# Small attentions with heads in 64-row halves, joint exponentials and maxima on bank pairs, and trial masks inside VectorE's operation

## The edit

Heads lie in two 64-row halves of the query and key buffers (48 rows of parts, row 48 the maximum), two in each half at places `j`, so a matmul of one half uses 48 or 49 rows. A slot or a trial is a pair of heads, one in each half, in a pair of banks. One ring of three pairs holds slots and trials alternately; each slot is followed by one trial. ScalarE takes one exponential over both banks, VectorE one maximum over both for tiles off the diagonal; on the diagonal VectorE adds the mask in the reducing operation, one for each bank, and the trial's mask matmul is gone. The score's mask is two matmuls of 64 rows a head instead of one of 128. Exponentials are weighed two steps behind, with a ring of four. A unit has 24 slots (26 with the null key's two). The layer-1 attention (`stage_attend_pairs`) already has this form of masked reduction; it isn't changed. `stage_attend` loses its branches for heads of 64 channels.

```diff
+    G, J, OUT_ROWS = 4, 2, 32
+    MAX_ROW = 48
...
+        self.keys = SEQ + 2 * null
+        self.first_key = 66 * null
+        shape = (HEADS // self.G, self.J, 2, 6 * width, BATCH)
+        self.q = nc.dram_tensor(f"{tag}_q_parts", (*shape, SEQ), BF16, kind="Internal").ap()
+        self.k = nc.dram_tensor(f"{tag}_k_parts", (*shape, self.keys), BF16, kind="Internal").ap()
...
+        self.q_sb = [s.sb(f"{tag}_q{i}", [P, J, 2, GRP], BF16) for i in range(2)]
+        self.k_sb = [s.sb(f"{tag}_k{i}", [P, J, SEQ + self.first_key], BF16) for i in range(2)]
...
+    LAG, E_RING, RING, DELAY = 2, 4, 3, 5
...
+        trials += [("max", j, t, part) for t in range(half * HT, (half + 1) * HT) for part in range(half + 1) for j in range(J)]
+        trials += [("null", half)] * h.null
+        trials += [("turn", half)]
...
+    own_at = {n: [m] for n, m in enumerate(asked[NSLOT - DELAY:])}
+    own_at[DELAY] = [turn_at[1]]
+    next_at = {n + DELAY: [m] for n, m in enumerate(asked[:NSLOT - DELAY])}
+    next_at[turn_at[0] + DELAY + 1].insert(0, turn_at[0])
...
+    order = []
+    for n in range(NSLOT):
+        order += [("slot", n)] + [("own", m) for m in own_at.get(n, ())] + [("next", m) for m in next_at.get(n, ())]
+    L = len(order)
+    pair_of_slot = {n: r % RING for r, (kind, n) in enumerate(order) if kind == "slot"}
+    pair_of_trial = {m: r % RING for r, (kind, m) in enumerate(order) if kind != "slot"}
+
+    def user_before(r, is_last):
+
+        return next((order[x % L], x < 0) for x in range(r - 1, r - 2 * L, -1)
+                    if x % L % RING == r % RING and not (is_last and x >= 0 and order[x][0] == "next"))
...
+        pairs = [s.ps(f"{tag}_pair{i}", [P, 2, GRP]) for i in range(RING)]
+        po = [s.ps(f"{tag}_po{half}", [P, GRP]) for half in range(2)]
...
+        def wait_free(eng, user, u):
+
+            (kind, n), earlier_unit = user
+            if kind == "slot":
+                eng.wait_ge(exp_done, NSLOT + (u - earlier_unit) * NSLOT + n + 1)
+            else:
+                of_unit = u + (kind == "next") - earlier_unit
+                eng.wait_ge(trial_read, 2 * NT + of_unit * NT + nth[n] + 1)
...
+                for x in range(2):
+                    for dst, src, length in ((q[b][head_rows(x, MAX_ROW), :, :, :].rearrange("r j y n -> r j (y n)"), h.q, SEQ),
+                                             (k[b][head_rows(x, MAX_ROW), :, KEYS - 2 * h.null:], h.k, h.keys)):
+                        got = src[bass.ds(i, 1), :, x, :, b, :].rearrange("a j r n -> r (a j) n")
+                        sp.dma_start(dst, got).then_inc(qk_in[b], 16)
...
+                sp.wait_ge(trial_read, 2 * NT + NT * (2 * i + b) + nth[turn_at[half]] + 1)
+                for x in range(2):
+                    for j in range(J):
+                        at = (x * J + j) * HT
+                        dst = q[b][64 * x + MAX_ROW:64 * x + MAX_ROW + 1, j, half, :]
+                        sp.dma_start(dst, max_rows[half][at:at + HT, :]).then_inc(max_in[half], 16)
...
-                    lhs = q[b][0:lead, 0, t // HT, g, t % HT * P:(t % HT + 1) * P]
-                    lo, hi = part * GRP, min((part + 1) * GRP, (t + 1) * P)
-                    diag = hi == (t + 1) * P
-                    ins = nc.tensor.matmul(bank[:, 0:hi - lo], lhs, k[b][0:lead, 0, g, lo:hi], start=True, stop=not diag)
-                    if diag:
-                        ins = nc.tensor.matmul(bank[:, t * P - lo:hi - lo], ident_b[:, :], above_b[:, :], start=False, stop=True)
...
+                    for x in range(2):
+                        rows = head_rows(x, MAX_ROW)
+                        ins = nc.tensor.matmul(pair[:, x, 0:hi - lo], q[b][rows, j, t // HT, t % HT * P:(t % HT + 1) * P],
+                                               k[b][rows, j, KEYS + lo:KEYS + hi], start=True, stop=True)
...
-                    for m in range(NT):
-                        ins = nc.tensor.matmul(bank[:, lo - first:], k[b][0:terms[m], m, g, t * P:(t + 1) * P],
-                                               q[b][0:terms[m], m, half, g, lo - first:], start=m == 0, stop=m == NT - 1 and not diag)
-                    if diag:
-                        ins = nc.tensor.matmul(bank[:, lo - first:lo - first + P], ident_b[:, :], below_b[:, :], start=False, stop=True)
...
+                    lo = first_query(st)
+                    diag = t >= half * HT
+                    for x in range(2):
+                        rows = head_rows(x, ROWS)
+                        ins = nc.tensor.matmul(pair[:, x, lo:], k[b][rows, j, KEYS + t * P:KEYS + (t + 1) * P], q[b][rows, j, half, lo:],
+                                               start=True, stop=not diag)
+                    for half_of in range(2) if diag else ():
+                        for x in range(2):
+                            rows = head_rows(x, 64)
+                            ins = nc.tensor.matmul(pair[:, x, lo:lo + P], halves_b[rows, 0, half_of, :], halves_b[rows, 1, half_of, :],
+                                                   start=False, stop=half_of == 1)
...
+                    wait_free(pe, before_slot[after is None][n], u)
                     score(i, b, n)
-                    for item in follow:
+                    for item in trials_at(n, (i, b), after):
+                        wait_free(pe, before_trial[after is None][item[2]], u)
...
-                    nc.scalar.activation(e[st % E_RING][:, g, lo:], ps[n % RING][:, lo:], ACT.Exp, scale=scale).then_inc(exp_done, 1)
...
+                        nc.scalar.activation(e[e_at[st]][:, 2 * j:2 * j + 2, lo:], got[:, :, lo:], ACT.Exp, scale=scale).then_inc(exp_done, 1)
...
-                    nc.vector.tensor_reduce(out=dst, in_=bank[:, 0:hi], op=ALU.max, axis=AX.X, negate=True).then_inc(trial_read, 1)
...
+                if kind == "max" and on_diagonal(m):
+                    j, t, part = of
+                    lo, hi = trial_keys(m)
+                    nc.vector.memset(mark[:, 10 + m:11 + m], 0.0)
+                    for x in range(2):
+                        ins = nc.vector.tensor_tensor_reduce(
+                            out=unused[:, at, x, 0:hi - lo], in0=pair[:, x, 0:hi - lo], in1=above[:, GRP - (hi - lo):], scale=-1.0,
+                            scalar=neg_max_left[:, x, j, t % HT:t % HT + 1] if part else -MASKED, op0=ALU.add, op1=ALU.min,
+                            accum_out=neg_max[t // HT][:, x, j, t % HT:t % HT + 1])
...
+                    ins = nc.vector.tensor_reduce(out=neg_max_left[:, :, j, t % HT], in_=pair[:, :, :], op=ALU.max, axis=AX.X, negate=True)
```

More of the change, by code:

```diff
@@ L1593, in stage_attend @@
     turn_at = [trials.index(("turn", half)) for half in range(2)]
[L1594 to L1602, removed]
+    NT = len(trials)
+    asked = [m for m in range(NT) if m not in turn_at]
+    assert len(asked) == NSLOT
+    own_at = {n: [m] for n, m in enumerate(asked[NSLOT - DELAY:])}
+    own_at[DELAY] = [turn_at[1]]
@@ new lines, in stage_attend @@
+    L = len(order)
[4 more added lines that the diff above has]
+                    if x % L % RING == r % RING and not (is_last and x >= 0 and order[x][0] == "next"))
+    before_slot = [{n: user_before(r, is_last) for r, (kind, n) in enumerate(order) if kind == "slot"} for is_last in (False, True)]
@@ new lines, in stage_attend @@
+    before_trial = [{m: user_before(r, is_last) for r, (kind, m) in enumerate(order) if kind != "slot"} for is_last in (False, True)]
+    tiled = [st for st in range(NS) if steps[st][1] != NULL]
+    e_at = {st: n % E_RING for n, st in enumerate(tiled)}
+    e_at.update({st: E_RING + half for st, (half, t) in enumerate(steps) if t == NULL})
+    step_before = [next(m - NS if m >= st else m for m in (*range(st - 1, -1, -1), *range(NS - 1, st - 1, -1)) if e_at[m] == e_at[st])
+                   for st in range(NS)]
@@ L1621, in stage_attend @@
[L1621 to L1627, removed]
+        e += [s.sb(f"{tag}_e_null{half}", [P, 2, GRP]) for half in range(2 * h.null)]
@@ new lines, in stage_attend @@
+        neg_max = [s.sb(f"{tag}_neg_max{half}", [P, 2, J, HT]) for half in range(2)]
+        neg_max_left = s.sb(f"{tag}_neg_max_left", [P, 2, J, HT])
+        max_rows = [s.sb(f"{tag}_max_rows{half}", [G * HT, P], BF16) for half in range(2)]
+        out_sb = s.sb(f"{tag}_out", [P, 2, GRP])
+        inverse = s.sb(f"{tag}_inverse", [P, 2, HT, G])
+        above = s.sb(f"{tag}_above", [P, GRP])
+        unused = s.sb(f"{tag}_unused", [P, RING, 2, GRP])
+        halves = s.sb(f"{tag}_halves", [P, 2, 2, P])
@@ L1651, in stage_attend @@
-        NP = len(pieces)
-        piece_at = {slot_end[H0 + LAG] + (0 if h.small else 1): (0,)}
-        late_at = {slot_end[LAG]: (1,)} if h.small else {slot_end[LAG]: (1,), slot_end[LAG] + 2: (2,)}
-        def pieces_after(unit, before, n):
-            return [(*unit, p) for p in piece_at.get(n, ())] + [(*before, p) for p in late_at.get(n, ()) if before]
-        def reads_of(half):
```

(91 more changed lines are left out.)

504 lines of the change are left out of this document (167 added, 337 removed).

## The program it belongs to

```python
# layer 3
Q, K, V = (heads(W_Q), heads(W_K), heads(W_V))      # 16 heads of 8
scores = jnp.einsum('bhqd,bhkd->bhqk', Q, K) / D_HEAD ** 0.5
scores = scores + causal
probs = jax.nn.softmax(scores, axis=-1)
out = jnp.einsum('bhqk,bhkd->bhqd', probs, V)
# layer 2: a null key stands in front of the keys, its value in front of the values
scores = (einsum(qs, ks_full) * sem_scale + einsum(qg, kg_full) * geo_scale)
scores = jnp.where(mask[None, None], scores, NEG)
```

## Baseline

| what | value |
|---|---|
| time, median of 3 | 2314.58 us |
| the profiled execution | 2312.99 us, span 2311.4 us, mean granted clock 0.913 |
| first small attention (layer 2) | about 1405 to 1710 us of the span |
| second small attention (layer 3) | about 1840 to 2135 us |
| TensorE: trials L1840, trial masks L1842 | 256.1 us, 117.1 us |
| TensorE: scores L1878, score masks L1881 | 246.2 us, 111.7 us |
| TensorE: exponentials by values L1909 | 164.1 us |
| VectorE: maxima L2065 | 768 of 550 ns, 381.8 us; those of 512 columns 684 ns |
| ScalarE: exponentials L1993 | 784 of 495 ns, 344.0 us |
| 1370 to 1405 us, ahead of the first small attention | TensorE busy 20.68 of 35 us, granted clock 0.60 |

### Its profile

One profiled execution on the slowest core, in us unless ns is written; L12 is line 12 of the kernel. 1 busy time (PEld: TensorE's weight loads), 2 busy tenths in 40 slices (PEclk: granted clock), 3 DMA queues, 4 the chain that ended last, 5 costly groups with the idle time before them and its releaser, 6 DMA issues. The chain is left out here.

```text
span 2311.4 us, 39037 instructions
## 1 busy us (share of the span) xinstructions
PE 1950.7 (84%) x12097; PEld 1210.2 (52%) x12097; DVE 1588.5 (69%) x3396; ACT 1132.2 (49%) x2099; POOL 761.3 (33%) x500
## 2 busy tenths in 40 slices
PE   5799999479999999999624469999986599998998
PEld 3267777246666666666412233444445334443776
DVE  6879999555555556555388666776737577774898
ACT  1055555235555555555412123666653246666554
POOL 0356767225555655555300020000014200000665
PEclk9899999679999999999867577999998679999999
DMA  1066666100000000000000041101022500110664
GB/s 41 0 142 149 144 143 143 29 3 4 1 2 2 0 2 2 0 2 0 11 0 0 1 139 27 29 14 27 14 60 54 145 15 15 28 27 2 154 148 105
DMA packets 56434, 105.48 MB, mean 46 GB/s; under 512 B 10132, under 2 KB 38324, under 8 KB 49192
## 3 DMA queue, kind: packets, MB, share of 16 engines
q1 hardware_dynamic: 55640, 103.76, 19.8%
q10 hardware_dynamic: 720, 0.79, 0.1%
HBM read 89.90 MB, written 14.55 MB: 45 GB/s over the span
## 5 line engine op out<-in xcount | busy, mean ns | idle before, releaser
L1306 POOL TENSOR_TENSOR a_e_lo_sb<-a_e_sb,a_e_hi_sb 128x1024 fp32r<-128x1024 f32 x192 | 350.5, 1834 | 340.1 <-ACT a_e_hi_sb L1448 340.0
L1993 ACT ACTIVATE a_e_sb<-a_ps 128x512 f32<-128x512 f32 (+3 forms) x784 | 344.0, 495 | 220.9 <-PE a_ps L1881 123.1
L2065 DVE TENSOR_REDUCE a_neg_max_sb<-a_pm 128x1 f32<-128x512 f32 (+3 forms) x768 | 381.8, 550 | 101.5 <-PE a_pm L1842 66.2
L989 POOL TENSOR_TENSOR e_hidden_sb<-e_prod_sb,e_share_sb 128x512 f32<-128x512 f32 x224 | 336.9, 1523 | 158.1 <-DVE e_prod_sb L953 134.0
L1840 PE MATMUL a_pm<-a_k_sb,a_q_sb 96*128 96x512 bf16 (+3 forms) x768 | 256.1, 351 | 26.9 <-DMA a_k_sb<-a_k_parts 22.8
L962 DVE TENSOR_TENSOR e_hid_lo_sb<-e_hidden_sb,e_hid_hi_sb 128x512 fp32r<-128x512 f32 x224 | 268.1, 1199 | 0.2
L1463 ACT ACTIVATE a_e_sb<-a_ps 128x1024 f32<-128x1024 f32 x192 | 155.7, 811 | 205.0 <-PE a_ps L1359 205.0
L1878 PE MATMUL a_ps<-a_q_sb,a_k_sb 97*128 97x512 bf16 (+3 forms) x768 | 246.2, 333 | 5.9 <-ACT a_e_sb L1993 5.5
L915 ACT ACTIVATE e_silu_sb<-e_pg 128x512 f32<-128x512 f32 x224 | 134.2, 599 | 198.2 <-PE e_pu L845 198.2
L1799 POOL COPY a_vv_sb<-a_v_sb 128x288 f32 (+1 forms) x16 | 7.1, 453 | 548.4 <-PE a_po L1909 479.2
L953 DVE TENSOR_TENSOR e_prod_sb<-e_pu,e_silu_sb 128x512 f32<-128x512 f32 x224 | 153.4, 685 | 27.5 <-ACT e_silu_sb L915 27.5
(11 more groups left out here) (332 smaller groups left out, 4034.1 us busy)
## 6 DMA issues: line engine op xcount, KB each, us to landing
e_share_sb<-e_shares SPq DMA_DIRECT2D x112, 512.0 KB, 6.3
e_gu_sb<-in_e_w SPq DMA_DIRECT2D x56, 128.0 KB, 5.5
a_q_parts<-a_q_part_sb SPq DMA_DIRECT2D x24, 256.0 KB, 3.3
a_q_sb<-a_q_parts SPq DMA_DIRECT2D x64, 96.0 KB, 3.0
e_dn_sb<-in_e_w SPq DMA_DIRECT2D x56, 64.0 KB, 6.1
a_k_parts<-a_k_part_sb SPq DMA_DIRECT2D x12, 256.2 KB, 3.9
a_k_sb<-a_k_parts SPq DMA_DIRECT2D x32, 96.1 KB, 3.3
a_k_parts<-a_k_part_sb SPq DMA_DIRECT2D x12, 256.0 KB, 3.7
```

Of the source, the lines that this page charges most:

```text
L989: nc.gpsimd.tensor_tensor(hidden[:, g, :], prod[g % 2][:, :], share[par][:, columns(g)], ALU.mult).then_inc(hidden_done, 1)
L1306: nc.gpsimd.tensor_tensor(e_lo[slot][:, :, lo:], e[slot][:, :, lo:], e_hi[slot][:, :, lo:].bitcast(F32), ALU.subtract).then_inc(e_split, 1)
L1993: nc.scalar.activation(e[st % E_RING][:, g, lo:], ps[n % RING][:, lo:], ACT.Exp, scale=scale).then_inc(exp_done, 1)
L2065: nc.vector.tensor_reduce(out=dst, in_=bank[:, 0:hi], op=ALU.max, axis=AX.X, negate=True).then_inc(trial_read, 1)
```

## Timing with the edit

Slower: a run takes 1.8% more time than it did.

The changed kernel takes 2360.93 us (median of 4, 2349.36 to 2361.41) against 2314.18 us: ratio 1.0184, 95% interval 1.0159 to 1.021. It is slower, where 2250 us was forecast. The profiled execution took 2361.41 us (span 2359.6 us), mean granted clock 0.881 against 0.913.

What follows compares the result with a forecast made beforehand. VectorE was to bound the small attentions' units, at 30 and 33 us with ring waits: 8 x 3.5 + 8 x 3.9 = 59 us, plus 5 from lead-ins and last units, 2314.6 - 64 = about 2250 us, range 2200 to 2300.

Steps and rivals of the forecast that it cites:

- ScalarE's work at about 21 us a unit: Small attentions: exponentials of 1024 at 1.03 us, where two of 512 took 1.20, make about 21 us a unit.
- VectorE's at 26.5: Small attentions: 8 joint maxima and 32 masked reductions, about 9.8 + 14.2, with outputs and turns some 26.5 us a unit.
- the 20 to 23 us of the forecast: TensorE in small attentions: half the trial and score matmuls and all trial masks go, leaving 20 to 23 us a unit.
- VectorE then becomes the limit: Small attentions: with TensorE at 20 to 23 us, VectorE's some 26.5 us a unit sets the pace.
- 30 and 33 us a unit: Unit times with waits added: 30 us in the second small attention, 33 in the first, which has two null slots more.
- the ring's price: Small attentions: waits in one ring of three pairs keep VectorE and ScalarE from their sums; 30 us in the second.
- the terms that I named: Per unit: 1 to 1.5 us for each of two turns of the maxima, about 2 us for unlike exponential and trial.
- the clock falls: TensorE, busy two thirds of the time, gets a lower clock: 21 us become over 35, kernel 2340 us; slower 0.11.
- The lead-ins, with the last units, were forecast 5 us shorter: Both small attentions: shorter lead-ins and last units may give 5 us more, beyond the units' 59 us.

## Review

### Why the prediction was wrong

**What held.** The forecast put ScalarE's work at about 21 us a unit and VectorE's at 26.5. The changed kernel shows 19.6 and 26.0 us in a unit of the second attention, 21.5 and 26.7 in one of the first. The heads in separate 64-row halves do run side by side, a joint exponential of 1024 took 1.02 us and a joint maximum 1.22. TensorE's work did fall, though not to the 20 to 23 us of the forecast: it is 26.4 us, partly at the lower clock, and 24.2 at the full clock in the run with lighter maxima, against 32.4 before.

**The step that failed: "VectorE then becomes the limit", at 30 and 33 us a unit.** The units came out at 33.8 us (second attention; 34.7 on average) and 37.3 (first; 38.0 on average), against 33.5 and 36.9 before. With maxima over only 128 columns of each tile, which took away 12 of VectorE's 26 us, and the lead-in mended, a unit of the second attention was 31.2 us at best and 32.6 on average, and one of the first attention 38.7: VectorE's work isn't the limit. What the traces show in its place is the loop TensorE, reader, TensorE through one ring of three bank pairs. In a unit of 33.85 us TensorE waits 6.1 us for ScalarE or VectorE to read a pair that it needs, and 1.0 us at the turn; before, in the second attention, it waited only for the turn, 1.0 us a unit. Before, slots and trials had three banks each, and a bank was one head. Now slots and trials share three pairs. TensorE works through a fixed order in which values' matmuls (1.06 us), output transposes (0.66 us) and null trials stand between two fillings. While it waits for the pair of three users ago, nothing else can be issued, and the readers run dry: ScalarE waits 14.6 us a unit for scores. With two pairs instead of three a unit took 51 to 54 us with the same work. I had put the ring's price at about 3.5 us beyond VectorE's sum (the terms that I named, twice 1 to 1.5 and 2, make 4 to 5, so 30.5 to 31.5 us and not 30); in the second attention it is 7.8 us (33.85 - 26.0) with the clock's part, and about 7 at the full clock (33.1 - 26.0). Nor is it something to be added to VectorE's sum: with VectorE at 13.9 us it was 17.3. TensorE's saved work turned into waiting.

The Trainium skill, TensorEngine Tiling (Array Packing), section Gotcha 1: PSUM Pressure, says that row tiles (matmuls in separate groups of rows, as the halves here) write to different PSUM banks and so raise the pressure on PSUM, the memory that these banks form. This kernel is built that way: pairing the halves made six banks into three places. No run here puts both halves into one bank.

**The clock was put as all or nothing.** The forecast gave the case "the clock falls" a time of 2340 us and a small chance, with TensorE's 21 us becoming over 35. The outcome lies on that side, but by another way: the clock falls for a part of every unit, and TensorE is busy for 26 to 34 us. Before, the steady units had 1.00; after, 0.95 in the usual unit of the second attention, 0.78 in one of them, and 0.83 to 0.91 in the first. What TensorE had done before it fell: busy for 0.40 of 1.7 us in one place.

A price can be estimated from units of one kernel with the same instructions: 33.85 us at a clock of 0.95 (3.4 us at the lower level) and 38.14 us at 0.78 (16.8 us), so 0.32 us for each us; with lighter maxima 31.2 us at 1.00 and 33.1 to 34.2 at 0.90 and 0.85, so 0.30 to 0.33; in the first attention, with one transfer for the maxima, the turn's wait filled and the lead-in one trial ahead, 35.9 us at 1.00 and 38.4 at 0.91, so 0.36. The lower level averages 9.4 us in a unit of the first attention and 6.1 in one of the second, so the clock's share is roughly 8 x 3.1 + 8 x 2.0 = 41 us: an estimate. It isn't independent of the ring's, because the clock rose to 1.00 (0.96 in the first attention) when TensorE's waits were filled with matmuls without effect. The few units that ran at 1.00 say the same more directly: 33.1 us in the second attention and 35.9 to 36.4 in the first, in kernels with some filler at the turn. That is about 3 us above the forecast of 30 and 33, and the rest of the 4.7 and 5.0 us by which the averages missed it goes with the clock. No filler that was tried gave a faster kernel. With TensorE kept busy by matmuls without effect, at a clock of 1.00, a unit was 35.4 us. With the values' matmuls issued two heads at a time, also at 1.00, it was 34.7 us, but there TensorE itself was busy for 33.4 of them.

The Trainium skill, TensorE: Matmul & The Clock Gate, section A second HAM failure mode: psum-queue depth-cycling, says that short idle times between groups of matmuls can make the clock oscillate. The traces here agree in the main: 1.00 in the steady units before, with TensorE 96% busy, and 0.78 to 0.95 in the changed kernel, with TensorE 78 to 87% busy and short holes. Yet units with TensorE 78 and 80% busy also kept 1.00 (the one of 31.2 us with lighter maxima, and the one of 33.1 us with the turn's wait filled), so the busy share alone doesn't tell when the clock falls.

**The lead-ins, with the last units, were forecast 5 us shorter; the lead-ins alone were 21 us longer.** That is the largest single part of the loss. From the first trial to the end of the first unit the two attentions took 74.7 and 71.6 us instead of 62.8 and 62.4. Ahead of the first unit TensorE issues a trial only when all earlier ones have been read, so that TensorE and VectorE take turns, with 0.4 to 0.7 us of VectorE's idle time at each of some 20 trials. I had read the loop for its number of trials and not for its wait. With trials one ahead of VectorE instead, the first trial to first score took 20.4 us instead of 31.8, and the kernel 2328.6 instead of 2360.9 us. About 21 us of those 32 lie in the lead-ins by the trace.

**What else is in the 47 us** (48 between the profiled spans: 21 in the lead-ins, 12 in the ten steady units, 10 here, 5 in the rest). The projection stage of the first small attention is 6.3 us longer, with stores of key parts of 1026 columns that land in 9.5 us instead of 3.9; why that is wasn't tried. 4 us are the wait for one unit's queries and keys, which come together. About 10 us come and go between programs in stretches that they share, so terms of that size aren't settled here.

**Rivals that fell.** That the four small transfers of the maxima hold the second half's scores: with one transfer the usual unit was 33.82 us. That the clock just behind the turn is to blame: with TensorE's wait at the turn filled by matmuls without effect the clock fell elsewhere and the kernel took 2362.6 us.

So the main cause: no unit became shorter, because the work taken from TensorE came back as waits in a ring of three shared pairs (6.1 us a unit where there had been none in the second attention; one pair less: 51 to 54 us a unit; half of VectorE's work less: still 31.2 to 34.2), and as a lower clock, which went with these waits; and with no gain in the units, a lead-in that waits for each trial (21 us in two attentions), with smaller terms ahead of it, made the kernel 1.8% slower.

What stays open: how the 7 us at the full clock divide between the ring's depth and TensorE's lumps. The run that was to split the lumps, with the values' matmuls issued two heads at a time, made them dearer instead, and none had a fourth pair. That three pairs are too few is read from TensorE's waits and from the run with two.

### What to carry to other kernels

When a change packs two users' buffers into one, count the places of the ring again and work out a cycle of fill, hand over, read, hand over with the longest lump that may stand in the filling engine's order; an engine's sum of work is only a lower bound, and relief for the engine that was full need not shorten a loop. TensorE brought from 96% to 80% busy with short holes may also lose its clock, here 0.3 to 0.4 us for each us at the lower level. Read the waits of every prologue as well as its amount of work, and time both apart from the steady state.

### What the runs showed of the hardware

- Matmuls of 48 rows in separate 64-row halves with separate banks ran side by side: two of 512 columns within 0.38 us, as one took before.
- Four fp32 groups with 32 output columns each, in four column groups, took 1.06 us together, and two of them took 1.05 us. Splitting such a set saves nothing.
- In the kernel before, the granted clock held 1.00 over ten steady units with TensorE 96% busy; in the changed one it fell in every one of ten, with TensorE 78 to 87% busy. A unit of another run kept 1.00 at 78%.
- Stores of bf16 rows of 1026 elements landed in 9.5 us where rows of 1025 had taken 3.9, and in 6.9 to 9.3 us in eight other programs with such rows. The cause wasn't tried.
- Stretches with the same instructions differed by some 10 us in all between programs, which a small experiment must not take for its own effect.
